# Reordering the second-half norm, the first key/value products and the output norm of a chunked two-layer block

## The edit

- The norm of the second half (`xh(c, 1, ..)` on ScalarE, the two transposes, their evictions and the mixes) stands one step earlier, at `u` 33 and 34, ahead of the group at `u` 35. Of the three groups at `u` 35, one is left; one goes to `u` 36, and the later ones stand two steps later each.
- The key/value/receptance products began with units 0, 1, 2, ... over all 512 tokens. Now units 0 and 1 first run over the first 256 tokens, then comes a group, then the second half of 0, units 3 and 4 and the rest in the order 0, 3, 1, 4, 2, with groups between. The fourth eviction of the ternary product stands between the first and the second mix of the second half, and the third mix is made in the same place.
- The quantised transposes of the second half are placed at `u` 44 and 46 (40 and 42 before).
- The reciprocals of the first attention half are made at group 35 (33 before), its transposes at groups 36 and 38 (34 and 36).
- The output norm's statistics are taken after each two evictions; the sum of neighbouring tokens (`y_mix`) is apart from the eviction of the norm and, for the first half, stands one step later.

```diff
--- before.py
+++ after.py
@@ -31,7 +31,7 @@
 
 NGRP = 69
 NPASS = 66
-AT_AT = {34: (0, 0), 36: (0, 1), 66: (1, 0), 68: (1, 1)}
+AT_AT = {36: (0, 0), 38: (0, 1), 66: (1, 0), 68: (1, 1)}
 
 
 def build_nc():
@@ -171,7 +171,7 @@
     freed = []
 
 
-    more = {35: 2}
+    more = {36: 1}
     steps = []
     for u in range(144):
         lo = steps[-1].stop if steps else 0
@@ -431,16 +431,12 @@
                 rs_tr(c + 1)
             if 20 <= u <= 23:
                 l1_tr(c, 0, u - 20)
-            now = sched(c, u)
-            if u == 35:
-                for s in now[:1]:
-                    step(c + 1, s)
-                now = now[1:]
+            if u == 34:
                 for k in range(2):
                     l1_tr(c, 1, k)
-            if u in (40, 42):
-                l1_tr(c, 1, 2 + (u - 40) // 2)
-            for s in now:
+            if u in (44, 46):
+                l1_tr(c, 1, 2 + (u - 44) // 2)
+            for s in sched(c, u):
                 step(c + 1, s)
             if u in (70, 74):
                 for k in range(2):
@@ -536,21 +532,49 @@
 
 
             tern(0, [weights(TN), weights(TN + 1)])
-            for q in range(24):
-                oc, m = q // 3, q % 3
+            wk = [weights(KVR)]
+
+            def kvr(q, lo, hi):
+                ps = Dps[bank["kvr", c, q] % 4]
+                src = (xk, xv, xr)[q % 3]
+                for k in range(8):
+                    ins = e.matmul(ps[:, lo:hi], ring[wk[q // 4] % RING][:, (q % 4) * 1024 + k * 128:
+                                                                         (q % 4) * 1024 + k * 128 + 128],
+                                   src[:, k * 512 + lo:k * 512 + hi], start=(k == 0), stop=(k == 7),
+                                   skip_group_check=True)
+                if hi == 512:
+                    done["kvr", c, q] = mark(ins)
+
+            for q in range(2):
+                take_bank(("kvr", c, q))
+                e.wait_ge(s_mix, 6 * c + 1 + q)
+                kvr(q, 0, 256)
+            after(c, 36)
+            e.wait_ge(s_mix, 6 * c + 4)
+            kvr(0, 256, 512)
+            take_bank(("kvr", c, 3))
+            kvr(3, 0, 512)
+            after(c, 37)
+            e.wait_ge(s_mix, 6 * c + 5)
+            kvr(1, 256, 512)
+            wk.append(weights(KVR + 1))
+            take_bank(("kvr", c, 4))
+            kvr(4, 0, 512)
+            take_bank(("kvr", c, 2))
+            e.wait_ge(s_mix, 6 * c + 6)
+            kvr(2, 0, 512)
+            freed[wk[0]] = n["m"]
+            after(c, 38)
+            after(c, 39)
+            for q in range(5, 24):
                 if q % 4 == 0:
-                    w = weights(KVR + q // 4)
-                if oc == 0:
-                    e.wait_ge(s_mix, 6 * c + 4 + m)
-                ps = take_bank(("kvr", c, q))
-                src = (xk, xv, xr)[m]
-                for k in range(8):
-                    ins = e.matmul(ps[:], ring[w % RING][:, (q % 4) * 1024 + k * 128:
-                                                         (q % 4) * 1024 + k * 128 + 128],
-                                   src[:, k * 512:(k + 1) * 512], start=(k == 0), stop=(k == 7))
-                done["kvr", c, q] = mark(ins)
+                    wk.append(weights(KVR + q // 4))
+                take_bank(("kvr", c, q))
+                kvr(q, 0, 512)
                 if q % 4 == 3:
-                    freed[w] = n["m"]
+                    freed[wk[q // 4]] = n["m"]
+                if q == 5:
+                    after(c, 40)
                 after(c, 36 + q)
             tern(1, [weights(TN), weights(TN + 1)])
 
@@ -741,7 +765,7 @@
             if u == 19:
                 xh(c, 0, 0)
                 xh(c, 0, 1)
-            if u == 34:
+            if u == 33:
                 xh(c, 1, 0)
                 xh(c, 1, 1)
             if u == 69:
@@ -804,13 +828,15 @@
                 squares(c + 1)
             for u in range(36):
                 after(c, u)
-            for q in range(24):
+            for s in sched(c, 36):
+                step(c + 1, s)
+            for q in [0, 3, 2] + list(range(5, 24)):
                 oc, m = q // 3, q % 3
                 k = bank["kvr", c, q]
                 if m == 0:
                     e.wait_ge(s_mm, done["kvr", c, q])
                     if oc == 0:
-                        e.wait_ge(s_mix, 6 * (c + 1))
+                        e.wait_ge(s_mix, 6 * c + 3)
                     if oc >= 2 or c:
                         e.wait_ge(s_scan, 16 * c + 2 * (oc - 2) + 2)
                     ek = slot(oc % 2)
@@ -827,7 +853,15 @@
                         e.wait_ge(s_rw, 8 * c + oc - 1)
                     e.activation(out=slot(4 + oc % 2), in_=Dps[k % 4][:], func=AF.Exp,
                                  scale=-1.0).then_inc(s_bank[k % 4], 1)
-                after(c, 36 + q)
+                if q == 3:
+                    after(c, 37)
+                elif q == 2:
+                    after(c, 38)
+                    after(c, 39)
+                elif q >= 5:
+                    if q == 5:
+                        after(c, 40)
+                    after(c, 36 + q)
             for u in range(60, 72):
                 after(c, u)
             for un in range(8):
@@ -884,7 +918,7 @@
                 if quarter_free(cc, pr, qr):
                     e.wait_ge(s_an, quarter_free(cc, pr, qr))
                 e.tensor_copy(raw[:, qr * 512:(qr + 1) * 512], Aps[:]).then_inc(s_raw, 1)
-            if g in (33, 64):
+            if g in (35, 64):
                 pr = g // 64
                 e.wait_ge(s_exp, 256 * cc + 128 * (pr + 1))
                 z, r = zi[:, 32 * pr:32 * pr + 32], zs[:, 32 * pr:32 * pr + 32]
@@ -1111,9 +1145,10 @@
                 own(e.tensor_copy(xcar[:].rearrange("q (k o) -> q k o", o=1), xln[:, :, 513:514]))
             join()
             mix(p, xk, CMK)
+            if p:
+                tern_evac(c, 0, 3)
             mix(p, xv, CMV)
-            if p == 0:
-                mix(p, xr, CMR)
+            mix(p, xr, CMR)
 
         def dif(p):
             return slot(2 * p, 2).bitcast(BF16).rearrange("q (k t) -> q k t", k=8)
@@ -1180,11 +1215,12 @@
                 e.wait_ge(s_xn, 4 * c + 2 * p + 2)
             xs = x1[:, t * D + hf * 512:t * D + hf * 512 + 512]
             e.tensor_tensor(xs, Dps[d][:], xs, ALU.add).then_inc(s_bank[d], 1)
-            if un % 4 == 3:
-                for b in range(4):
+            if un % 2 == 1:
+                for b in (un % 4 - 1, un % 4):
                     kd = bank["wo", c, 4 * p + b]
                     e.wait_ge(s_bank[kd % 4], kd // 4 + 1)
                     own(stats(x1, 2 * p + b % 2, b // 2, st6c))
+            if un % 4 == 3:
                 join()
                 for i in range(2):
                     t = 2 * p + i
@@ -1193,18 +1229,19 @@
 
         def y_evac(c, p, k):
             ln_evac(("yh", c, p, k), k, p, yn, CG2, CB2)
-            if k == 1:
-                if p == 0:
-                    first_col(c, yn, ycar)
-                join()
-                kd = bank["yh", c, p, 1]
-                e.wait_ge(s_bank[kd % 4], kd // 4 + 1)
-                lo = 256 * p
-                if p:
-                    own(e.tensor_copy(ycar[:].rearrange("q (k o) -> q k o", o=1), yn[:, :, 513:514]))
-                e.tensor_tensor(ymT.rearrange("q (k t) -> q k t", k=8)[:, :, lo:lo + 256],
-                                yn[:, :, 2 + lo:2 + lo + 256], yn[:, :, 1 + lo:1 + lo + 256],
-                                ALU.add).then_inc(s_ym, 1)
+
+        def y_mix(c, p):
+            if p == 0:
+                first_col(c, yn, ycar)
+            join()
+            kd = bank["yh", c, p, 1]
+            e.wait_ge(s_bank[kd % 4], kd // 4 + 1)
+            lo = 256 * p
+            if p:
+                own(e.tensor_copy(ycar[:].rearrange("q (k o) -> q k o", o=1), yn[:, :, 513:514]))
+            e.tensor_tensor(ymT.rearrange("q (k t) -> q k t", k=8)[:, :, lo:lo + 256],
+                            yn[:, :, 2 + lo:2 + lo + 256], yn[:, :, 1 + lo:1 + lo + 256],
+                            ALU.add).then_inc(s_ym, 1)
 
         def fv_evac(c, p, b):
             hf, i = b // 2, b % 2
@@ -1242,22 +1279,22 @@
                 l1_evac(c, 0, u - 20)
             if u == 26:
                 mixes(c, 0)
-            if u == 35:
+            if u == 34:
                 for k in range(2):
                     l1_evac(c, 1, k)
                 mixes(c, 1)
-            if u == 38:
+            if u == 41:
                 xq2(c, 1, 0)
                 xq2(c, 1, 1)
-            if u in (40, 42):
-                l1_evac(c, 1, 2 + (u - 40) // 2)
+            if u in (44, 46):
+                l1_evac(c, 1, 2 + (u - 44) // 2)
             if u in (70, 74):
                 for k in range(2):
                     y_evac(c, (u - 70) // 4, k)
+            if u in (71, 74):
+                y_mix(c, (u - 70) // 4)
             for s in sched(c, u):
                 step(c + 1, s)
```

(5 more changed lines are left out.)

## What the kernel has to compute

```python
xn = _ln(x, ln1_g, ln1_b)
xp = _shift(xn)                                   # the token before
k = (xn * mix_k + xp * (1.0 - mix_k)) @ Wk
v = (xn * mix_v + xp * (1.0 - mix_v)) @ Wv
r = jax.nn.sigmoid((xn * mix_r + xp * (1.0 - mix_r)) @ Wr)
wkv = _wkv(k, v, time_decay, time_first)          # scan over tokens
x = x + r * wkv @ Wo
yn = _ln(x, ln2_g, ln2_b)
yp = _shift(yn)
kk = jnp.square(jax.nn.relu((0.5 * yn + 0.5 * yp) @ Wfk))
rr = jax.nn.sigmoid(yn @ Wfr)
return x + rr * (kk @ Wfv)
# beside it: _L1_ffn, x quantised to 8 bits times a ternary weight
# layer 0: q = k = v = x @ wq, softmax attention in 64-wide heads, and a
# feed-forward branch with quantised activations and ternary weights
```

## Baseline

| what | value |
|---|---|
| time before, median of 3 runs | 4087.3 us (4085.62 to 4591.86) |
| the profiled execution's own time | 4076.57 us |
| its span (slowest core) | 4075.0 us |
| spans of the 8 cores | 4045.2 to 4075.0 us |
| mean granted TensorE clock | 0.938 to 0.942 |
| TensorE busy | 3675.6 us (90%) |
| ScalarE busy | 2398.6 us (59%) |
| VectorE busy | 1956.9 us (48%) |
| GpSimd busy | 701.0 us (17%) |
| chain that ended last | PE 73%, DMA 8%, DVE 8%, ACT 4%, issue 4% |

### Profiler output for the unedited kernel

The page is one execution under the profiler, slowest core; times in us unless marked ns, Lnnn a source line. Parts: engine busy times, 40 slices in busy tenths (PEclk is TensorE's granted clock), DMA queues, the critical chain, the costliest instruction groups (busy, mean ns, idle before and its releaser), DMA issues.

```text
span 4075.0 us, 81087 instructions; the slowest of 8 cores (4045.2 to 4075.0 us)
## 1 busy us (share of the span) xinstructions
PE 3675.6 (90%) x27452; PEld 1791.5 (44%) x27452; DVE 1956.9 (48%) x3105; ACT 2398.6 (59%) x5843; POOL 701.0 (17%) x1013
## 2 busy tenths in 40 slices
PE   2665978699999999999999999999999999999888
PEld 2322543344544454444544454444544454444443
DVE  2455536324574266525563356525563356424652
ACT  1654537565478546875478547875478547864131
POOL 2111112201122003301122013301122012200130
PEclk9555989899999999999999999999999999999999
DMA  6796697856532744346533744355532744354535
GB/s 182 159 279 225 175 200 149 150 184 225 186 136 109 253 148 175 115 166 220 193 119 108 257 161 166 109 182 207 198 121 102 259 161 158 116 197 166 207 140 196
DMA packets 98492, 708.91 MB, mean 174 GB/s; under 512 B 11588, under 2 KB 11636, under 8 KB 24176
## 3 DMA queue, kind: packets, MB, share of 16 engines
q1 hardware_dynamic: 81936, 608.26, 43.1%
q0 software_dynamic: 16160, 95.46, 10.7%
HBM read 702.62 MB, written 68.16 MB: 189 GB/s over the span
## 4 chain that ended last, share of the span: by engine, by line
PE 73%; DMA 8%; DVE 8%; ACT 4%; issue 4%; POOL 1%; another core or an unknown queue 1%; DVEq 0%; ACTq 0%; POOLq 0%; SPq 0%
PE ps L474 11%; PE ps L510 10%; PE ps L596 10%; PE ps L613 10%; PE ps L548 7%; PE ps L301 5%; PE ps L284 5%; PE ps L267 3%; PE ps L339 3%; DMA ring<-wb 3%; PE ps L489 3%; DMA wb<-tmp 2%; PE ps L529 2%; ACT E L682 2%; PE ps L565 1%
## 5 line engine op out<-in xcount | busy, mean ns | idle before, releaser
L682 ACT ACTIVATE E<-ps,mcols 128x512 bf16<-128x512 f32 x2048 | 1377.8, 684 | 558.3 <-PE ps L301 539.4
L510 PE MATMUL ps<-ring,H 128*128 128x512 bf16 x2048 | 472.0, 380 | 23.6 <-DMA ring<-wb 23.6
L474 PE MATMUL ps<-ring,xqT 128*128 128x512 bf16 x2048 | 487.2, 381 | 1.0 <-DVE rsT L1036 1.0
L596 PE MATMUL ps<-H,ring 128*128 128x512 bf16 x2048 | 467.8, 383 | 5.5 <-DMA ring<-wb 5.5
L301 PE MATMUL ps<-V,E 128*128 128x64 bf16 x8192 | 365.7, 200 | 105.8 <-DVE raw L886 104.4
L613 PE MATMUL ps<-ring,H 128*128 128x512 bf16 x2048 | 458.2, 379 | 0.0
L284 PE MATMUL ps<-qpk 64*128 64x512 bf16 x2048 | 417.7, 408 | 32.6 <-ACT E L682 31.7
L301 PEld LDWEIGHTS ps<-V,E 128*128 128x128 bf16 x8192 | 293.3, 102 | 344.8 <-issue 343.2
L682 ACT ACTIVATION_READ_ACCUMULATOR E<-ps,mcols 128x1 f32 x2048 | 414.2, 202 | 0.0
L1411 DVE TENSOR_TENSOR H<-tmp 128x512 bf16<-128x512 f32 x256 | 178.4, 700 | 454.8 <-ACT tmp L853 454.8
L474 PEld LDWEIGHTS ps<-ring,xqT 128*128 128x128 bf16 x2048 | 201.0, 98 | 244.8 <-issue 5.3
(11 more groups left out here) (207 smaller groups left out, 4534.1 us busy)
## 6 DMA issues: line engine op xcount, KB each, us to landing
ring<-wb SPq DMA_DIRECT2D x526, 1024.0 KB, 5.6
wb<-wc POOLq DMA_DIRECT2D x30, 1024.0 KB, 24.3
H<-wl SPq DMA_DIRECT2D x13, 2048.0 KB, 20.3
wb<-tmp POOLq DMA_DIRECT2D x18, 1024.0 KB, 14.5
out<-xA POOLq DMA_DIRECT2D x32, 512.0 KB, 5.4
xA<-x POOLq DMA_DIRECT2D x28, 512.0 KB, 6.6
x<-wl SPq DMA_DIRECT2D x5, 2048.0 KB, 14.8
xA<-wl SPq DMA_DIRECT2D x4, 2048.0 KB, 27.2
```

Source lines behind the costliest of these rows:

```text
L474: e.matmul(ps[:], xqT[:, k * 512 + t * 128:k * 512 + t * 128 + 128], ring[w % RING][:, k * 512:(k + 1) * 512], start=(k == 0), stop=False)
L510: ins = e.matmul(pss[i][:], hqT[p][:, fb * 256 + i * 128:fb * 256 + i * 128 + 128], ring[w % RING][:, (fb % 8) * 512:(fb % 8) * 512 + 512] ...
L596: ins = e.matmul(ps[:], ring[w % RING][:, (fb % 4) * 1024 + k * 128: (fb % 4) * 1024 + k * 128 + 128], ymT[:, k * 512:(k + 1) * 512], star ...
L682: e.activation(out=E[:, es + 512 * a:es + 512 * a + 512], in_=Sps[2 * (s % 2) + a][:], func=AF.Exp, scale=1.0 / 32.0, bias=mcols[:, 2 * pr ...
```

## On the chip

Change in run time: -0.44%.

The changed kernel takes 4069.3 us (median of 5 runs, four of them from 4064.5 to 4072.2 us), against 4087.3 us before: a ratio of 0.9956, with a 95% interval of 0.9937 to 0.9976. That is 18 us less, where 50 us had been forecast.

A forecast was written before the change was run, and what follows sets the result against it. TensorE, busy 90% of the span, was taken as the bound. Seven chunks at 7.8 us (3.3 plus 4.5) make 55 us, plus some 3 us from the last; less losses, 50 us: 4037 us, range 4012 to 4070 us.

The forecast's parts named there:

- the first place: Second-half norm and first key/value products: spreading attention groups between half-width products was to win 3.3 us net a chunk.
- I expect 4.5 us of the 5.6 us back: Around the output norm: of TensorE's waits for scaled rows, late evictions and normed tokens, 4.5 us a chunk would go.
- forecast about 2.7 us earlier: Output norm's start: halved statistics (1.23 of 2.46 us) and the moved 1.2 us token sum would advance it 2.7 us.
- TensorE waits 4.3 us a chunk for the exponentials: Three back-to-back attention groups by the second-half norm: TensorE waits 4.3 us for ScalarE, then some 0.8 us for mixes.
- the forecast's own sum: Second-half norm and first key/value products: waits of 4.3 and 0.8 us, less 1.5 to 2 us new, net 3.3 us.
- only its idle time can be won: Whole kernel: TensorE is busy for 90% of the span, so a gain can come only from its waits.
- The new waits: First key/value products: a 3.2 us mix against 2.8 us of products, plus the moved eviction, leaves 1.5 to 2 us.
- the way to 4100 us: Third product waits for a bank freed after all three mixes; VectorE falls 8 us behind every chunk; no separate chance given.
- The extra half-width matmuls: First key/value products: sixteen more half-width matmuls a chunk were to cost next to nothing.
- Net 3.3 us: Second-half norm and first key/value products: gain a chunk after new waits, expected from TensorE's idle time.
- The 3 us of the last chunk: Last chunk, without a next chunk beside it: some 3 us of its 7.4 us wait would be won.

The follow-up runs named there:

- the output norm's part alone: Kernel before plus only statistics in two parts, token sum behind the last eviction, first-half reciprocals and transposes two groups later: 4102.2 us, some at a lowered clock.

## Looking back

### Why the prediction was right in direction and wrong in size

The forecast was 4037 us (4012 to 4070 us), 50 us less; measured were 4069.3 us, 18 us less (ratio 0.9956, 0.9937 to 0.9976). "Within 2%" held. The size did not: 7.8 us a chunk were expected, 1.9 us came (454.38 to 452.47 us for the fourth chunk). The forecast gave 4.5 us a chunk to the output norm and 3.3 us to the first place, which is the second-half norm and the first key/value products. Measured were 0.65 us and 1.4 us.

The main cause of the small gain is ScalarE's queue in the receptance stage, the products behind the output norm: the whole change took 0.65 us a chunk off the output product, receptance and first feed-forward stages, and 2.70 us once the receptance gate was made lighter for ScalarE in both kernels. What did come, came mostly from elsewhere: 1.4 of the 1.9 us a chunk are from the first place, where TensorE got back a full clock worth 2.4 us. The step that failed was "I expect 4.5 us of the 5.6 us back". It counted TensorE's waits in that place one by one, for the scaled attention rows (2.0 us), for ScalarE's evictions (2.0 us) and for the normed tokens (1.6 us), as if each could be removed by itself. But one queue stood behind them. From the timeline after: a receptance unit takes ScalarE 2.05 us (1698.22 to 1700.27 us), a group's four exponentials 2.65 us (1704.56 to 1707.21 us), the norm's scaling 2.36 us. Eight units, four groups and one scaling, the work that comes with the stage, make 16.4 + 10.6 + 2.4 = 29.4 us. The stage lasted 28.8 us before and 29.0 us after, and 2.6 us of that work ran on behind its end. TensorE was only busy for 23.7 us of it. Removing one wait of TensorE therefore mostly lengthened the next: the output product, the receptance stage and the first feed-forward stage changed by -0.86, +0.21 and 0.00 us, 0.65 us less in all.

The statistics did arrive earlier, as forecast: the aggregate came 4.4 us after the start of the stage before and 1.6 us after it now. But the scaling, forecast about 2.7 us earlier, began 7.1 us after the start before and 6.7 us now. ScalarE had a group's exponentials and the gates of two units to do first (6.8 us before), and in the kernel before it waited for the norm's factors for only 0.25 us. Four runs bear on this:

- With the scaling one unit earlier on ScalarE, the wait for the normed tokens fell from 25.6 to 10.7 us and the wait for evictions rose from 11.5 to 29.8 us; the ratio to the kernel before was 0.9955, as with the plain change. So it is not this place in the order.
- With the logarithm and the last exponential of the gate cut to 32 of 512 columns, the receptance stage fell from 29.0 to 25.0 us and the kernel to 4024.2 us.
- With the gate so cut in the kernel before as well, the whole change took 2.70 us a chunk off the three stages (121.24 to 118.54 us), with the full gate 0.65 us (124.70 to 124.05 us). The kernel went from 4056.3 us (median of 4051.1 to 4071.5 us) to 4024.2 us, by 32 us instead of 18 us.
- With the gate so cut and the output norm's part left out, the three stages took 121.74 us: that part was then worth 3.20 us a chunk, with the full gate 1.04 us (125.09 to 124.05 us).

So the 4.5 us were not all there in any case: 2.70 us could be had over the kernel before, and ScalarE's load took about 2 us of them. One of the waits, the 2.0 us for an eviction, stayed at 2.0 us even with the light gate; it comes from the order, in which that eviction stands behind four exponentials.

ScalarE is not the only one that paces the stage. It is busy for 25.4 of 29.0 us, and 2.3 us of the rest it waits for one receptance product that TensorE ran at a lowered clock, in 3.57 us instead of 1.89 us. In the kernel before, this product ran at full clock in 15 of 48 chunks, and the stage then took 27.3 us in the mean instead of 28.8 us. In the kernel after it ran slowly in all 48. The forecast had no term for this; it cost about 0.46 us a chunk (15/48 of 1.47 us, an estimate from these lengths). It does not explain the missing 3.9 us: among chunks with the slow product alone, the change gives 0.98 us in the three stages with the full gate and 2.55 us with the cut one.

The first place was forecast at 3.3 us net, and there too steps failed.

- "TensorE waits 4.3 us a chunk for the exponentials" was put on this place, but only 2.3 us of the 4.3 us stood there; 2.0 us stood in the receptance and first feed-forward stages. By the forecast's own sum that leaves 1.3 us instead of 3.3 us. That 1.4 us were measured is no proof of that sum, as the parts below show.
- The moved work was not priced where it landed. The ternary and key/value stages got 3.10 us shorter (76.61 to 73.51 us), but one attention group had left them, as the changed table postpones the rest. The last stage grew by 1.74 us (68.29 to 70.03 us), with one group more and 0.6 us more wait for scaled rows. Net of that the first place gives 1.4 us.
- That "only its idle time can be won" failed too. TensorE's idle time in the ternary and key/value stages did not fall: 3.55 us before (76.61 less 73.06 busy), 4.00 us after (73.51 less 69.51). There the waits for exponentials fell from 2.3 to 1.2 us and that for the second-half norm's rows (0.6 us) went, the wait for a mix stayed at 0.6 us, and 1.8 us for banks came. What fell was busy time, by 3.55 us: some 1.1 us are the group that left, and the rest is clock. In the kernel before, a stretch with short waits for ScalarE left TensorE at a lowered clock, and the first products ran slowly: in the third row below the granted clock is 0.65 over 6.79 us, in which TensorE was busy throughout, so about 6.79 x 0.35 = 2.4 us were lost. After the change it is 1.00. These stages took 76.5 to 77.0 us in all 48 chunks before and 73.3 to 74.1 us in all 48 after. With the first place changed alone they took 73.50 us, with the output norm's part alone 76.63 us.

The kernel before, at the end of the group before the products and in the products, then the kernel after (stretch, length, busy times of TensorE, weight load, VectorE, ScalarE and GpSimd, clock, DMA share, GB/s):

```profile
2053.90:2054.50 0.60, 0.37 (x1) 0.09 (x1) 0.60 (x3) 0.57 (x2) 0.00 (x0) 1.00 0.00 0
2054.60:2056.16 1.56, 1.55 (x17) 0.96 (x17) 1.56 (x5) 0.27 (x1) 0.00 (x0) 0.50 0.00 0
2056.71:2063.50 6.79, 6.79 (x34) 2.47 (x35) 6.08 (x16) 2.52 (x7) 0.00 (x0) 0.65 0.00 0
```

```profile
2056.10:2070.60 14.50, 11.94 (x102) 6.59 (x98) 14.12 (x30) 9.44 (x26) 3.07 (x11) 1.00 0.22 73
```

The clock had fallen by 2054.60 us, and the wait for the mix came only at 2056.16 us. So what went before the fall are the waits for the rows of the second-half norm (0.65 us) and for the exponentials (0.3 to 0.84 us each). Which of these it takes was not tried.

The new waits had been put at 1.5 to 2 us; they are 0.6 us for a mix and 1.8 us for banks, 2.4 us in all. The largest one, 1.5 us, is the third product, whose bank VectorE frees after the third mix. That is the mechanism the forecast had named as the way to 4100 us; it cost 1.5 us, not 8 us.

The extra half-width matmuls cost next to nothing, as forecast: sixteen of them took 1.91 us, eight full ones 1.89 us.

"Net 3.3 us" was thus near the 3.10 us of the stages by chance: the idle time it counted on stayed, and a clock it had not looked at came back. The 3 us of the last chunk came as 2.5 us (375.3 to 372.8 us).

The first place alone gave -0.87 us a chunk and a ratio of 0.9975, the output norm's part alone -0.64 us; both together -1.91 us. The rest of 0.4 us is joint (0.8 us in the means over all cores, -0.86, -0.27 and -1.94 us): with the groups moved, the receptance stage is 29.57 us without and 28.99 us with the output norm's part. Which of that part's three pieces does this was not tried.

### What to carry to other kernels

Before you add up the waits that end in one stage, add up the work of the engine that releases them: if its queue is as long as the stage, removing one wait mostly lengthens the next. Count each wait in the stage in which it stands, as a window of 200 us covers several. A piece of work that leaves a stage has to be priced where it lands; compare whole periods, not stages. And look at the busy time beside the waits: short stalls can cost more in the clock of the work behind them than in idle time.

### What the runs showed of the hardware that was not expected

The low clock after a stretch of short waits, and its absence once the groups were spread between products, was worth more than the waits: 2.4 us a chunk in the key/value products, 0.65 against 1.00 granted, while the idle time went from 3.55 to 4.00 us. The Trainium skill, "TensorE: Matmul & The Clock Gate", section "HAM oscillation — how this bites in real kernels", describes a kernel in which TensorE waits for data in every round of its loop and falls back to half the clock in every round. The trace agrees on the return of the low clock in every chunk, but here the waits were short, 0.3 to 0.8 us each, and most were for ScalarE instead of a DMA.

In the receptance stage a lowered clock cost nothing in one place and 1.5 us in the next. The sixteen transposes of the norm took 1.05 us at full clock and 1.86 us at the lowered one, and the wait behind them was shorter by as much (2.0 and 1.2 us): after the change the stage took 29.0 us either way. But the product behind that wait took 3.1 to 3.6 us in place of 1.89 us, and ScalarE had to wait for it, for 2.2 us in place of 0.65 us in the kernel before. There the stage was 28.8 us in the mean with the slow product and 27.3 us with the fast one; with the gate cut to 32 columns after the change it was 25.1 and 23.4 us.
